# Attention and ternary feed-forward in one kernel: the last output products among the last heads, four score banks there, the last normalisation on VectorE, and a new order of all work

## The chip, the cores and the metric

One core of one Trainium2 chip runs the kernel; nothing is shared with other cores. The metric is the device time of one execution in microseconds. A profile of one execution gives the busy time of every engine: TensorE (PE, with its weight loads as PEld), VectorE (DVE), ScalarE (ACT), GpSimd (POOL) and SyncE (SP), which issues all transfers.

## What is computed

`x` is (4, 512, 512), four batches of 512 tokens. Cut to what matters:

```
xn  = layernorm(x)
q, k, v = xn @ wq, xn @ wk, xn @ wv       # 16 heads of 32, 8 key/value heads; q and k rotated (rope)
scores  = q k^T / sqrt(32) + maximum(block mask, causal mask)
attn    = softmax(scores) v @ wo
wu, wg, wd = ternary(W_up), ternary(W_gate), ternary(W_down)   # mean |W| times -1, 0 or 1
ffn     = (silu(xn @ wu^T) * (xn @ wg^T)) @ wd^T
out     = x + attn + ffn
```

The block selection takes the 8 best blocks of 4, that is, all of them, so the block mask is 0 everywhere, and with it the maximum of the two masks: every query sees all 512 keys, and the kernel computes no mask.

## The kernel before

Nearly every fp32 value goes through TensorE as a pair of fp16 numbers, high and low part. Activations and weights are scaled by powers of two; a projection adds three products (high-high, high-low, low-high) for each of four blocks of 128 columns, so that one tile of 128 tokens takes 12 matmuls. The ternary weights are fp8 and exact, so that a feed-forward product takes 8 matmuls.

**Slots.** After a start (the list `BEFORE`, lines 111 to 126: weights read, first layernorm, ternary weights, projections and row maxima of the first heads), the kernel runs 64 slots, one for each of 4 batches x 16 heads. A slot `n` does for head `n`: scores of key tiles 0 and 1 ("scores 0", into PSUM banks 0 and 1), two exponentials of these on ScalarE (`exp_act`, L729 to fp32, L732 to fp16), the low part of the probabilities on VectorE (`lo_part`, L987: fp32 minus fp16), then the same for key tiles 2 and 3 in the same two banks ("scores 1"), which wait until the exponentials of the first half have read them. The products with the values of head `n - 1` (`values_pe`, L1212 and L1215: 32 small matmuls) stand before "scores 1"; then ScalarE copies the output and the denominators to SBUF (`out_act`, L745), VectorE takes reciprocals (L1005), and GpSimd normalises and splits them (`attn_pool`, L533 to L538).

**The feed-forward beside it.** Chunk `c` of 64 (16 chunks of 128 hidden columns in each batch) is done beside head `n` with `chunk(n) = n + 1 + (number of EXTRA slots before n)`: up product into bank 2, gate product into bank 3 (L1177, 8 matmuls each), tanh on ScalarE (L740), two VectorE operations (L993, L1000), and GpSimd's split in two fp16 parts (`hidden_pool`, L545 and L548). Slots in `EXTRA` (L101) take a second chunk. So the last slots, 60 to 63 here, have no chunk. Four chunks make one quarter `k`; its four down products `("d", k, t)` (L1127, 8 matmuls each) follow at the offsets of `DOWN_AT` (L104) behind the slot of the quarter's last chunk (`slot_of`).

**Stages at places.** Everything else is a stage at one of seven places (0 to 6) of a slot, by the tables `BESIDE` (L44, the same for all batches) and `FIRST` (L78, batch 0 alone): `q`, `kv` projections (L1052), `khi`, `qhi` splits after the rotation, `kt`, `qt` transposes, `m` row maxima (a 96-row score product, L1091, then a VectorE maximum, L913; 32 for each group of 8 heads), `mrow` the maxima as rows (m_tok, L926 and L928, transposed at L1042, sent by SyncE into the stacked queries), `at` the transpose of four finished heads and its copy (L699), `w` the output projection of one token tile (L1152, 12 matmuls, then y at L948 and the store), `ln`, `xs`, `x` the layernorm of the next batch, `sign` and `tern` the two passes that make a quarter of a ternary weight (L714 on ScalarE, L849 on VectorE), `sum` the sums of magnitudes (L706 or L970, by `SUMS_DVE`), `womax` to `wolo` the preparation of wo. `TURNED_DVE` names the units of `kv` and `q` whose rotation VectorE does (L860 to L868); the others are copied by ScalarE (L654) and rotated by GpSimd (L509 to L515). All engines walk the same tables, each in its own program order; `LATER` and `LATER_BEFORE` move a kind of stage by some places on one engine. Nothing is moved at run time: each engine waits for semaphores in the order written.

**PSUM.** Banks 0 and 1 hold scores, 2 and 3 up and gate, 4 the values, and 5 to 7 (called a, b, c) rotate among the stages; in the start banks 0, 1 and 4 (d, e, f) are used by stages too.

**The end.** After slot 63 come the values of the last head, and the list `LAST` (L158): "early w", the first 9 of 12 matmuls for each of the four tiles of the output projection (36 matmuls); the transpose and copy of heads 60 to 63; then for each tile the last 3 matmuls, the sum into y and the store.

## Time and profile before

| | us |
|---|---|
| median of 3 executions | 769.15 |
| lowest, highest | 767.89, 771.24 |
| the profiled execution | 766.37 |
| its span | 764.6 |
| TensorE, VectorE busy | 694.0, 572.3 |
| ScalarE, GpSimd busy | 507.4, 493.4 |

Slots begin at 77 us (the first scores are issued at 77.5), so that 77 us are the start. Batches 0, 1, 2 and 3 begin at about 77, 254, 420 and 583 us, and the last head's scores are issued at about 738 us. Busy time is the time in which at least one instruction of the engine is under way. A matmul's end is modelled, and successive matmuls overlap in the timeline: eight of 512 columns start 1.73 us apart as a block, and are shown as 1.89 or 1.90. The granted clock is TensorE's, 1.00 being 2.4 GHz and 0.50 being 1.2 GHz; a value between is a mean over a stretch.

### The profile page before, as it was taken

How to read it: one execution, taken by the hardware profiler on the slowest of the kernel's cores; microseconds unless marked ns; L12 is line 12 of the kernel's file. 1: busy time of each engine (PE TensorE's matmuls, PEld its weight loads, DVE VectorE, ACT ScalarE, POOL GpSimd, SP SyncE). 2: the span in 40 equal slices, each digit the busy share in tenths (PEclk: the TensorE clock that was granted, in tenths of full speed). 3: DMA queues.
4: the chain of work that ended last, by engine and by line, in shares of the span. 5: the costliest groups of instructions: out<-in, count | busy, mean ns of one | idle time of the engine just before them, and what ended most of it. 6: DMA issues, size and time to landing. Idle time of an engine off the chain costs nothing.

```text
span 764.6 us, 14412 instructions
## 1 busy us (share of the span) xinstructions
PE 694.0 (91%) x5552; PEld 374.4 (49%) x5552; DVE 572.3 (75%) x844; ACT 507.4 (66%) x625; POOL 493.4 (65%) x626
## 2 busy tenths in 40 slices
PE   1965779889899999999999999999999999999867
PEld 1531444445545564555655565545655555545433
DVE  6899988886698868884489768884489668785561
ACT  3568677687785775556767676658767675456770
POOL 2220794799965597576976597577975696436730
PEclk9996898999999999999999999999999999999998
DMA  9930221001210100021000000030000000010001
GB/s 318 387 128 2 69 98 46 11 2 35 77 36 22 57 1 1 15 98 57 1 1 2 3 1 2 15 97 2 1 2 1 2 2 15 1 42 2 2 1 55
DMA packets 18467, 32.67 MB, mean 43 GB/s; under 512 B 2400, under 2 KB 3552, under 8 KB 18400
## 3 DMA queue, kind: packets, MB, share of 16 engines
q1 hardware_dynamic: 18400, 31.76, 12.1%
q8 instruction: 44, 0.72, 0.4%
q14 instruction: 23, 0.19, 0.1%
HBM read 27.43 MB, written 4.19 MB: 41 GB/s over the span
## 4 chain that ended last, share of the span: by engine, by line
PE 62%; POOL 17%; DVE 11%; issue 6%; ACT 3%; DMA 1%; DVEq 0%; SPq 0%; POOLq 0%; ACTq 0%
PE psum L1177 21%; PE psum L1127 11%; PE psum L1052 6%; PE psum L1152 5%; PE psum L1169 5%; PE psum L1091 5%; PE psum L1212 3%; PE psum L1042 3%; DVE mx L913 3%; POOL rope_b L509 2%; PE psum L1215 2%; POOL r L515 2%; POOL hid L545 2%; POOL r L514 2%; POOL hid L548 2%
## 5 line engine op out<-in xcount | busy, mean ns | idle before, releaser
L729 ACT ACTIVATE p<-psum,few 128x1024 f32<-128x1024 f32 x128 | 142.8, 1115 | 99.5 <-PE psum L1169 96.9
L987 DVE TENSOR_TENSOR pp<-p,pp 128x1024 f16<-128x1024 f32 x128 | 170.0, 1328 | 44.5 <-ACT pp L732 44.5
L913 DVE TENSOR_REDUCE mx<-psum 128x1 f32<-128x512 f32 x256 | 166.2, 680 | 31.4 <-PE psum L1091 31.0
L732 ACT ACTIVATE pp<-psum,few 128x1024 f16<-128x1024 f32 x128 | 142.0, 1109 | 0.0
L1177 PE MATMUL psum<-xn_t,t_up 128*128 128x512 f16 x512 | 131.0, 385 | 4.4 <-DVE t_up L849 4.4
L1177 PE MATMUL psum<-xn_t,t_gate 128*128 128x512 f16 x512 | 128.4, 379 | 0.0
L1127 PE MATMUL psum<-t_down,hid 128*128 128x512 fp8e4 x512 | 121.0, 379 | 3.5 <-POOL hid L548 2.1
L533 POOL TENSOR_TENSOR norm_s<-osb 128x128 f32<-128x128 f32 x64 | 30.3, 473 | 121.9 <-DVE rden L1005 121.9
L545 POOL TENSOR_TENSOR hid<-h,few 128x512 f16<-128x512 f32 x64 | 90.3, 1410 | 10.6 <-DVE h L1000 10.5
L1052 PE MATMUL psum<-w_qkv,xn_t 128*128 128x256 f16 (+1 forms) x576 | 94.8, 319 | 1.3 <-issue 1.1
L1091 PE MATMUL psum<-kst,stq 96*128 96x512 f16 x256 | 87.3, 395 | 6.7 <-DVE mx L913 3.0
L548 POOL TENSOR_TENSOR hid<-h,hid 128x512 f16<-128x512 f32 x64 | 79.9, 1248 | 5.0
L1177 PEld LDWEIGHTS psum<-xn_t,t_up 128*128 128x128 fp8e4 x512 | 49.5, 98 | 65.9 <-DVE t_up L849 5.3
L1169 PE MATMUL psum<-stq,kst 98*128 98x512 f16 x256 | 76.6, 380 | 4.0 <-ACT pp L732 3.4
L1127 PEld LDWEIGHTS psum<-t_down,hid 128*128 128x128 f16 x512 | 48.8, 98 | 61.1 <-POOL hid L548 4.1
L1177 PEld LDWEIGHTS psum<-xn_t,t_gate 128*128 128x128 fp8e4 x512 | 49.3, 97 | 58.1 <-issue 0.2
L1052 PEld LDWEIGHTS psum<-w_qkv,xn_t 128*128 128x128 f16 x576 | 57.6, 101 | 36.7 <-issue 6.0
L1000 DVE SCALAR_TENSOR_TENSOR h<-th,psum 128x512 f32<-128x512 f32 x64 | 43.7, 682 | 39.1 <-PE psum L1177 27.4
L1212 PE MATMUL psum<-va,pp 128*128 128x65 f16 x1024 | 61.4, 193 | 6.3 <-DVE pp L987 6.3
L520 POOL TENSOR_TENSOR tk<-r,tk 128x256 f16<-128x256 f32 x48 | 41.0, 856 | 33.3 <-ACT tk L614 33.0
L1212 PEld LDWEIGHTS psum<-va,pp 128*128 128x128 f16 x1024 | 50.7, 97 | 17.7 <-DVE pp L987 8.2
L1215 PE MATMUL psum<-va,pp 128*128 128x33 f16 x1024 | 59.3, 178 | 0.0
(126 smaller groups left out, 1016.4 us busy)
## 6 DMA issues: line engine op xcount, KB each, us to landing
x_in<-x SPq DMA_DIRECT2D x16, 256.0 KB, 3.5
y<-x SPq DMA_DIRECT2D x16, 256.0 KB, 3.5
out<-y SPq DMA_DIRECT2D x16, 256.0 KB, 2.1
hid<-w_up_t SPq DMA_DIRECT2D x2, 1024.0 KB, 9.0
pp<-w_down_t SPq DMA_DIRECT2D x2, 1024.0 KB, 11.5
pp<-wq SPq DMA_DIRECT2D x1, 1024.0 KB, 8.6
...
```

The source lines that it names most:

```text
L545: nc.gpsimd.tensor_tensor(hid[:, n % 8, 0, :], h32[:, n % 2, :], one[:].to_broadcast([P, D]), ALU.mult).then_inc(hid_done, 1)
L548: nc.gpsimd.tensor_tensor(hid[:, n % 8, 1, :], h32[:, n % 2, :], hid[:, n % 8, 0, :], ALU.subtract).then_inc(hid_done, 1)
L729: nc.scalar.activation(p32[:, half, :], scores, ACT.Exp, scale=SC)
L732: nc.scalar.activation(ph[:, n % 2, 2 * half:2 * half + 2, :].rearrange("p a n -> p (a n)"), scores, ACT.Exp, scale=SC).then_inc(exp_done, 1)
L913: nc.vector.tensor_reduce(mx[:, t, h:h + 1], psum[:, bank_of(stage), :], AX.X, ALU.max).then_inc(free[uses[stage][0]], 1)
L987: nc.vector.tensor_tensor(pl[:, n % 2, rows, :].rearrange("p a n -> p (a n)"), p32[:, half, :], ph[:, n % 2, rows, :].rearrange("p a n -> ...
L1052: m = nc.tensor.matmul(psum[:, bank_of(stage), 0:hi - lo], xn_t[:, b % 2, xp, c, t * P:(t + 1) * P], w_qkv[:, wp, c, lo:hi], start=k == 0, ...
L1091: nc.tensor.matmul(psum[:, bank_of(stage), :], stq[0:STK, h, t * P:(t + 1) * P], kst[0:STK, b % 2, h // 2, :], start=True, stop=True).then ...
L1127: m = nc.tensor.matmul(psum[:, bank_of(stage), :], hid[:, e % 8, i % 2, t * P:(t + 1) * P], t_down[:, e % ET, :], start=i == 0, stop=i == 7)
L1169: m = nc.tensor.matmul(psum[:, SCORES + k, :], kst[0:ROWS, b % 2, h // 2, kt * P:(kt + 1) * P], stq[0:ROWS, h, :], start=True, stop=True)
L1177: m = nc.tensor.matmul(psum[:, bank, :], w[:, c, e * P:(e + 1) * P], xn_t[:, b % 2, s_, c, :], start=k == 0, stop=k == 7)
L1212: nc.tensor.matmul(psum[:, OUT_BANK, at:end], ph[:, n % 2, kt, q_], v[:, kt, h // 2, :], start=kt == 0, stop=False)
```

## The change

1. **A table of each slot's order.** `SLOT` replaces the loops written out for each engine. On TensorE the order differs from before in one thing: "values" stands before the stages of place 2, not behind them. On VectorE `silu` stands behind place 1, not before it. On GpSimd the split of the hidden chunk stands behind place 4, not before it. ScalarE's order is the same.
2. **Four banks of scores in slots without a chunk** (`lone(n)`, slots 60 to 63): both halves of the scores are issued at the slot's beginning, the second half into banks 2 and 3. The first half waits for the first exponentials of the head before, not for all four.
3. **Output products of the last batch.** The 12 matmuls of a tile are cut in four groups `("c", t, c)` of three, one for each four heads `c`, and placed by the table `END` in slots 62 and 63 and behind them. Their banks are 6, 7, 0 and 1, held from the first group to the last. The copy of the last four heads' transpose is cut in two halves, with a semaphore `at_half` after the first.
4. **The last head** is normalised by VectorE out of PSUM (`last_head_dve`), without ScalarE's copy and without GpSimd.
5. **All laid out anew:** `BESIDE`, `FIRST`, `BEFORE`, `LATER`, `LATER_BEFORE`, `EXTRA`, `DOWN_AT`, `SUMS_DVE` and `TURNED_DVE` have new contents. The amount of work is the same but for what moves between engines: the rotation of one more unit and one more sum of magnitudes go from VectorE to the others.

```diff
-    3: {0: [("m", 0, 1, 11), ("m", 0, 1, 12), ("qhi", 0, 1, 3), ("m", 0, 1, 13)], 2: [("m", 0, 1, 14)],
-        5: [("m", 0, 1, 15)], 6: [("w", -1, 0), ("m", 0, 1, 16)]},
-    4: {0: [("m", 0, 1, 17), ("m", 0, 1, 18)], 2: [("m", 0, 1, 19)], 3: [("m", 0, 1, 20)], 5: [("m", 0, 1, 21),
-        ("qt", 0, 1, 3), ("ln", 1), ("w", -1, 2)], 6: [("xs", 1, 0), ("m", 0, 1, 22)]},
...
-    14: {0: [("m", 1, 0, 27), ("m", 1, 0, 28)], 2: [("m", 1, 0, 29), ("m", 1, 0, 30)], 3: [("m", 1, 0, 31)],
-        4: [("at", 0, 2)]},
-    15: {0: [("mrow", 1, 0)]},
...
+    3: {0: [("m", 0, 1, 14), ("m", 0, 1, 15)], 1: [("m", 0, 1, 16), ("m", 0, 1, 17)], 3: [("at", -1, 3),
+        ("m", 0, 1, 18)], 5: [("m", 0, 1, 19)]},
+    4: {0: [("m", 0, 1, 20)], 1: [("qt", 0, 1, 3), ("m", 0, 1, 21), ("ln", 1)], 3: [("w", -1, 1)], 6: [("w", -1, 2),
+        ("xs", 1, 0), ("m", 0, 1, 22)]},
...
+    14: {0: [("m", 1, 0, 27), ("m", 1, 0, 28)], 1: [("m", 1, 0, 29)], 2: [("m", 1, 0, 30)], 3: [("m", 1, 0, 31)]},
+    15: {0: [("mrow", 1, 0)], 1: [("at", 0, 2)]},
...
 FIRST = {
-    0: {0: [("m", 0, 0, 30)], 1: [("m", 0, 0, 31), ("mrow", 0, 2)], 2: [("sign", 2, 0), ("tern", 0, 1)],
-        3: [("tern", 2, 0), ("tern", 0, 3)]},
-    3: {3: [("sign", 0, 2)], 6: [("tern", 0, 2)]},
-    5: {3: [("sign", 2, 2)]},
-    6: {5: [("sign", 2, 1)]},
-    7: {0: [("tern", 2, 2)], 2: [("tern", 2, 1)]},
-    8: {3: [("sign", 1, 3)], 5: [("tern", 1, 3)]},
-    11: {5: [("sign", 2, 3)]},
-    12: {0: [("tern", 2, 3)], 6: [("womax",)]},
+    0: {0: [("tern", 2, 0), ("m", 0, 0, 31), ("mrow", 0, 2)], 1: [("tern", 1, 2)], 3: [("tern", 0, 2)]},
+    1: {1: [("sign", 2, 1)]},
+    4: {4: [("sign", 2, 2)]},
+    6: {4: [("sign", 1, 3)]},
+    7: {2: [("tern", 2, 1)], 5: [("tern", 2, 2)]},
+    9: {1: [("tern", 1, 3)]},
+    10: {5: [("sign", 2, 3)]},
+    11: {1: [("tern", 2, 3)]},
+    12: {6: [("womax",)]},
...
-SUMS_DVE = ((0, 1), (0, 2), (0, 3), (1, 0), (2, 1))
-TURNED_DVE = (("kv", 0, 0), ("kv", 0, 1), ("kv", 0, 2), ("kv", 0, 3), ("q", 0, 0, 2), ("q", 0, 0, 1), ("q", 0, 0, 0))
+SUMS_DVE = ((0, 1), (0, 3), (1, 0), (2, 0))
+TURNED_DVE = (("kv", 0, 0), ("kv", 0, 1), ("kv", 0, 2), ("kv", 0, 3), ("q", 0, 0, 0), ("q", 0, 0, 1))
...
-EXTRA = (13, 22, 54)
+EXTRA = (10, 11, 56)
...
-DOWN_AT = ((1, 4), (2, 1), (2, 5), (3, 5))
-
-LATER = {("ACT", "mrow"): 2, ("ACT", "up"): 2, ("ACT", "x"): 1, ("ACT", "xs"): 1, ("DVE", "up"): 2}
+DOWN_AT = ((1, 4), (2, 1), (2, 4), (3, 4))
+
+
+SLOT = {
+    "PE": ["scores 0", "up 0", 0, "up 1", 1, "values", 2, "scores 1", "gate 0", 3, "gate 1", 4, 5, 6],
+    "ACT": ["exp 0", 0, "tanh", 1, 2, "out", "exp 1", 3, 4, 5, 6],
+    "DVE": [0, "lo 0", 1, "silu", 2, "denominators", 3, "gate", "lo 1", 4, 5, 6],
+    "POOL": [0, 1, 2, "normalise", 3, 4, "hidden", 5, 6],
+}
+
+
+END = {
+    62: {3: [("c", 0, 0)]},
+    63: {0: [("c", 0, 1), ("c", 1, 0)], 4: [("c", 2, 0), ("c", 0, 2)], 5: [("c", 2, 2), ("c", 1, 2)],
+        6: [("c", 2, 1)]},
+    64: {0: [("c", 1, 1), ("c", 3, 0), ("at", 3, 3), ("c", 3, 2), ("c", 1, 3), ("c", 0, 3), ("w", 3, 0), ("w", 3, 1),
+        ("w", 3, 2), ("c", 3, 1), ("c", 2, 3), ("w", 3, 3), ("c", 3, 3)]},
+}
+
+LATER = {("ACT", "at"): 1, ("ACT", "khi"): 1, ("ACT", "mrow"): 2, ("ACT", "qhi"): 1, ("ACT", "xs"): 1,
+         ("DVE", "tern"): 1, ("DVE", "v"): 2, ("POOL", "gate"): 5, ("POOL", "kv"): 1, ("POOL", "q"): 1}
...
+def lone(n):
+
+    return chunk(n) >= B * ET
...
+        def scores_bank(n, half):
+            return UP_BANK if lone(n) and half == 1 else SCORES
...
+                turned_ = bank16(bank_of(stage)).rearrange("p (s n) -> p s n", s=2)
+                if (b, c) == (B - 1, C - 1):
+                    nc.scalar.copy(a_t[:, :, c, 0:S // 2], turned_[:, :, 0:S // 2]).then_inc(at_half, 1)
+                    nc.scalar.copy(a_t[:, :, c, S // 2:S], turned_[:, :, S // 2:S]).then_inc(free[uses[stage][0]], 1)
...
+        def last_head_dve(dve):
+            n = B * H - 1
+            j = n % 2
+            dve.wait_ge(pv_done, n + 1)
+            dve.wait_ge(attn_done, n)
+            o = psum[:, OUT_BANK, 0:T * VC].rearrange("p (t d) -> p t d", t=T)
+            hi, lo = (a_tok[:, (n // 4) % 2, k, :, n % 4 * HD:(n % 4 + 1) * HD] for k in range(2))
+            nc.vector.reciprocal(rden[:, j], o[:, :, 2 * HD:VC]).then_inc(rden_done, 1)
+            nc.vector.tensor_copy(norm_s[:], o[:, :, 0:HD]).then_inc(attn_step, 1)
+            dve.wait_ge(attn_step, 2 * n + 1)
+            nc.vector.tensor_tensor(norm_a[:], o[:, :, HD:2 * HD], norm_s[:], ALU.add).then_inc(attn_step, 1)
+            dve.wait_ge(rden_done, n + 1)
+            dve.wait_ge(attn_step, 2 * n + 2)
+            r = rden[:, j].to_broadcast([P, T, HD])
+            nc.vector.tensor_tensor(norm_s[:], norm_a[:], r, ALU.mult).then_inc(attn_step, 1)
+            nc.vector.tensor_tensor(hi, norm_a[:], r, ALU.mult).then_inc(attn_step, 1)
+            dve.wait_ge(attn_step, 2 * n + 4)
+            nc.vector.tensor_tensor(lo, norm_s[:], hi, ALU.subtract).then_inc(attn_done, 1)
...
+            if kind == "c":
+                t, c = at
+                if c == 0 and t >= 2:
+                    pe.wait_ge(exp_done, 2 * B * H - 1)
+                if c == 3 and t < 2:
+                    pe.wait_ge(at_half, 1)
                 else:
-                    output_product(stage, range(9, 3 * C))
-            if kind == "early w":
-                for c in range(3):
                     emptied(pe, ("at", B - 1, c))
-                for t in range(T):
-                    output_product(("w", B - 1, t), range(9))
+                output_product(("w", B - 1, t), range(3 * c, 3 * c + 3))
...
-            ge(pe, exp_done, 2 * n + half)
+            if lone(n - 1):
+                ge(pe, exp_done, 2 * n + half - 1)
+            elif lone(n) and half == 1:
+                pe.wait_ge(h32_ready, B * ET)
+            else:
+                ge(pe, exp_done, 2 * n + half)
```

The new `BEFORE` list orders the start so that slot 0 is reached with five ternary passes and eight sign passes done or issued (four and six before), and with row maxima 0 to 30 of the first group (0 to 29 before).

## Rows read from the trace of the kernel before

**Rows 1.** The page: busy us, share, instructions.

```profile
PE 694.0 (91%) x5552; PEld 374.4 (49%) x5552; DVE 572.3 (75%) x844; ACT 507.4 (66%) x625; POOL 493.4 (65%) x626
```

**Rows 2.** Stages: length, busy us (count) by engine, TensorE's clock, DMA share, GB/s.

```profile
0.00:77.00 77.00, 43.49 (x249) 23.54 (x250) 65.08 (x114) 47.80 (x54) 15.71 (x28) 0.89 0.58 207
77.00:254.00 177.00, 159.45 (x1249) 84.95 (x1249) 148.28 (x203) 126.84 (x153) 135.46 (x154) 0.96 0.14 43
254.00:420.00 166.00, 163.90 (x1337) 89.88 (x1337) 123.34 (x185) 111.58 (x145) 121.91 (x158) 1.00 0.08 27
420.00:583.00 163.00, 161.18 (x1353) 88.97 (x1351) 119.17 (x183) 112.47 (x147) 121.02 (x157) 1.00 0.05 14
583.00:741.00 158.00, 151.03 (x1279) 80.08 (x1277) 110.79 (x154) 104.62 (x125) 96.03 (x125) 1.00 0.02 8
741.00:764.60 23.60, 14.92 (x91) 7.00 (x90) 5.67 (x8) 4.08 (x6) 3.28 (x8) 0.85 0.12 44
```

**Rows 3.** The same columns, for two stretches of 20 us.

```profile
60.00:80.00 20.00, 12.99 (x47) 5.16 (x46) 18.09 (x29) 17.40 (x15) 2.28 (x3) 0.67 0.13 41
...
140.00:160.00 20.00, 16.41 (x130) 7.92 (x127) 17.55 (x31) 14.13 (x20) 15.10 (x16) 1.00 0.00 1
```

**Rows 4.** The chain of waits in batch 0: start, us, what.

```profile
127.27 1.61 DVE t_up L849
...
137.02 2.38 DVE stats L777 x4
```

**Rows 5.** Groups: operation, count | busy us, mean ns | idle before.

```profile
L913 DVE TENSOR_REDUCE mx<-psum 128x1 f32<-128x512 f32 x256 | 166.2, 680 | 31.4 <-PE psum L1091 31.0
...
L548 POOL TENSOR_TENSOR hid<-h,hid 128x512 f16<-128x512 f32 x64 | 79.9, 1248 | 5.0
...
L614 ACT CAST tk<-r 128x512 f16<-128x512 f32 x48 | 29.8, 623 | 20.3 <-POOL r L515 15.4 <-PE psum L1042 2.6 <-DVE r L868 2.1
...
L860 DVE TENSOR_TENSOR osb<-psum,cos_t 128x256 f32<-128x256 f32 x7 | 3.0, 422 | 3.2 <-PE psum L1052 3.0
...
L849 DVE SCALAR_TENSOR_TENSOR t_gate<-p,few,t_gate 128x2048 fp8e4<-128x2048 f32 x1 | 2.3, 2344 | 0.0
...
L970 DVE TENSOR_REDUCE sums<-a_t 128x1 f32<-128x2048 f32 x1 | 2.3, 2277 | 0.0
...
L714 ACT ACTIVATE t_gate<-y,few 128x2048 fp8e4<-128x2048 f32 x1 | 2.0, 2009 | 0.0
...
L868 DVE TENSOR_TENSOR r<-osb 128x128 f32<-128x128 f32 x7 | 2.0, 283 | 0.0
```

**Rows 6.** TensorE's waits from 77 to 97 us: us, times, longest.

```profile
PE psum L1042 <- DVE m_tok L928: 2.9, 1, 2.9
```

**Rows 7.** Timeline of the start: start, us, engine, operation, count, idle before.

```profile
68.69 3.24 PE L1177 MATMUL psum<-xn_t,t_up 128*128 128x512 f16 x8 [4.38 <-DVE t_up L849]
```

**Rows 8.** Timeline of heads 60 and 61.

```profile
720.03 0.61 PE L1169 MATMUL psum<-stq,kst 98*128 98x512 f16 x2 [0.48 <-ACT pp L732]
...
722.82 2.24 POOL L548 TENSOR_TENSOR hid<-h,hid 128x512 f16<-128x512 f32 x1
...
725.12 1.90 PE L1127 MATMUL psum<-t_down,hid 128*128 128x512 fp8e4 x8 [1.66 <-POOL hid L548]
...
727.49 1.11 ACT L729 ACTIVATE p<-psum,few 128x1024 f32<-128x1024 f32 x1 [1.88 <-PE psum L1169]
```

**Rows 9.** Timeline of the end.

```profile
744.16 1.45 DVE L987 TENSOR_TENSOR pp<-p,pp 128x1024 f16<-128x1024 f32 x1 [1.50 <-ACT pp L732]
...
745.67 0.40 PE L1212 MATMUL psum<-va,pp 128*128 128x65 f16 x4 [3.70 <-DVE pp L987]
...
757.25 1.01 ACT L699 COPY a_t<-psum 128x1024 f16<-128x1024 f16 x1 [9.63 <-PE psum L1042]
...
758.41 2.75 PE L1152 MATMUL psum<-w_o,a_t 128*128 128x512 f16 x12 [1.19 <-ACT a_t L699]
```

**Rows 10.** The chain of waits at the end.

```profile
747.21 9.56 PE psum L1152 x36
```

198 lines of the change are left out of this document (98 added, 100 removed), and 69 rows, old and new, of tables (BEFORE, BESIDE).

## The prediction, made before the changed kernel was run

> **What bounds the kernel now.** I read the page first, then the busy time by stage, then the chain of waits and the timeline of the stages where TensorE isn't busy. TensorE works 694.0 of 764.6 us [rows 1], so at most 70.6 us can go without less matmul work, and the change removes no matmul. The stages show where they lie [rows 2]: 33.5 us idle before the first scores (0 to 77), 17.5 in batch 0 (77 to 254), 2.1 and 1.8 in batches 1 and 2, 7.0 in batch 3, nearly all behind 720 us, and 8.7 after 741. Between 254 and 720 TensorE is the limit, and there an order can only lose or keep. In the start VectorE is the limit (65.1 of 77 us busy, 18.1 of 20 between 60 and 80, with ScalarE at 17.4 there [rows 2, 3]), and TensorE, often waiting, is granted 0.67 of its clock in that stretch, so that its work there is also slow. In batch 0 the chain goes through VectorE, a ternary pass and the next batch's layernorm statistics among it [rows 4]. At the end, heads 60 to 63 have no chunk of the feed-forward left: TensorE waits for exponentials, and after the last head come 36 output products in a row, one transpose, one copy and 12 more products [rows 8 to 10].
>
> **End, heads 60 to 63.** In the profile the sequence is: scores of head 60 at 720.03 (0.48 us after TensorE was ready), down product (15, 0) only at 725.12 because GpSimd's split of the last hidden chunk ended there, first exponential of head 61 at 727.49 after 1.88 us of ScalarE idle [rows 8]. The change moves the third extra chunk from slot 54 to 56, and with it the last of the four down products of quarter 14 from slot 58 to 59, behind the gate product of the last chunk. One such product is 8 matmuls, 1.73 us at full clock (1.90 with its pipeline [rows 8]). So the last chunk and GpSimd's split come 1.7 earlier, and so does head 61: -1.7. From there I walk the four-bank order. Slot 61: both scores (0.43 each), down product 1.73, then values (about 0.9: the last head's 1.54 at half rate, scaled by 1.90 to 3.24 for 8 matmuls [rows 7 to 9]) stand ahead of the copy of the output, so the second exponential starts 3.5 us after the first against 3.05 before: +0.45. Slot 62: the second half's scores are there already, the wait for them (0.43 us) goes: -0.4. Slot 63: the copy of the transposed heads 56 to 59 (1.01 us) now stands between its two exponentials and takes the cover of the same wait: 0. So four banks by themselves bring about nothing: ScalarE's own work (sixteen exponentials of 1.11 that overlap a little, 17; four small copies, 1.5; two copies of 1.01, 2: 20.5 us) nearly fills the 23.4 us from 720.7 to 744.1 [rows 8, 9], and the down products stand in the way of the rest. The bounds are -3 (all of ScalarE's waits gone) and +1 (the two lo parts crowd GpSimd's split, next paragraph). The values of the last head run 1.54 us from 745.67 to 747.21, after TensorE had waited 3.70 [rows 9, 10]; with output products between it does not wait that long and they take 0.9, so -0.6. Sum -2.3: they end at 744.9 of this execution's time.
>
> A row on GpSimd speaks against the denser order: its split of the hidden chunk took 2.24 us beside VectorE's lo parts, where the group's mean is 1.25 [rows 5, 8]. The Trainium skill (GPSIMD Engine Reference, "8. Key points") says that GpSimd shares its SBUF interfaces with VectorE, and contends with instructions that have two SBUF inputs, as the lo part has. The trace agrees (2.24 against 1.25). By it the split of the last chunk could cost 1.0 more; it is held up already before the change, so that the sum stays as it is.
>
> **End, after the last head.** Before: 17.4 us from 747.21 to 764.6. That is 36 products in 9.56 (0.266 each, where full clock gives about 0.216), transposes, a copy of 1.01, 12 products to 761.16, and 3.4 for the last sum, the store and the end [rows 9, 10]. After: each row tile's 12 products are cut into four groups of three, 16 in all, and eight of them stand in the slots of heads 62 and 63: (0,0) in 62, (0,1), (1,0), (2,0), (0,2), (2,2), (1,2), (2,1) in 63. That is 5.2 us at full clock, and TensorE is idle for some 10 us between 720 and 747. The last five of them wait for the scores' banks or for the copy of heads 56 to 59, both free before the last exponential ends. Two groups (1.3 us) cover the last head's normalising. VectorE's six operations there, three of them from PSUM, have as nearest rows 0.28 (128x128, SBUF) and 0.42 (128x256 from PSUM) [rows 5]; 6 x 0.28 and 0.2 of gaps are 1.9 (bounds 1.7 and 2.8; I take the row of their size). Transposes 0.5, half a copy 0.6 (half of 1.01 with its fixed part). So at +3.0 us the first products with the last columns start; group (3,2) is done by then, and five follow ((1,3), (0,3), (3,1), (2,3), (3,3)), 3.25 us: +6.3, and 0.5 for semaphores. With the same 3.4 behind, 10.2 against 17.4: -7.2. If all of TensorE's work behind the last head ran at the lower level, as 8 matmuls in 3.24 us do in the start [rows 7], its 24 products would cost 4.5 more, -2.7; if nothing is added for semaphores and normalising takes 1.7, -7.9. I take -7.2: with eight groups ahead of it TensorE is busy before the last head.
>
> The granted clock bears on this twice. After 3.70 us without work the last values show the half rate, and the stage from 741 has 0.85 of full clock [rows 2, 9]. The Trainium skill (TensorE: Matmul & The Clock Gate, "What's actually happening") says that the throttled state is the default and activity releases it. The trace agrees; by this rule every microsecond of wait that a new order adds is paid a second time in the work behind it, which is the slow rival below.
>
> **Start (to the first scores).** ScalarE gets more: one more sum of magnitudes (priced as a sign pass, which reads the same 2048 elements in 2.0), two more sign passes (2.0 each) and a small copy (0.4): +6.4 us. VectorE gives away one sum (2.27) and one of its seven rotations (two of 0.42, two of 0.28: 1.4) and takes one more ternary pass (2.34) and one maximum (0.6): -0.7 [rows 5]. GpSimd gains the rotation, hidden: it works 15.7 of 77 us [rows 2]. VectorE is the limit, so -0.7; of ScalarE's 6.4 some lies beside its own idle time (29 us in this stage, but only 2.6 between 60 and 80 [rows 2, 3]). Bounds for ScalarE: 0 and +6.4. I take +1.5, since only the last two passes can fall where it is full. Net +1.
>
> **Batch 0.** Three stalls are touched. The rows of maxima of heads 4 to 7: TensorE waited 2.9 us for them, as VectorE did two ternary passes first [rows 6]; now they stand ahead of all three of that slot: -2, the rest being given back, since GpSimd's rotation for the next transposes is late there anyway. A ternary pass leaves slot 3 and one leaves slot 12 (2.34 each), three maxima leave slot 4 (1.9), where the layernorm statistics stand: 6.5 us off VectorE where TensorE idles (3.6 of 20 us between 140 and 160 [rows 3]). In exchange two extra chunks stand in slots 10 and 11 instead of 13 and 22: 3.5 us of matmul each ahead of slot 12. Half of the 6.5, -3. Slot 1 gets 3.2 us more ScalarE work (a sign pass of 2.0 and two casts of 0.62): +1. The other 150 or so moved maxima, transposes and projections I cost at 0 (-3 to +4: 17.5 us of idle time bound the gain, one badly placed wait of two or three us in a head or two the loss). Net -4.
>
> **Batches 1 to 3 to 720.** 0, from -2 to +4: TensorE has about 6 us of idle time to give. `values` one place earlier waits for a lo part that is then 2 us old; `silu` one place later and the hidden split after place 4 are covered by TensorE's backlog. **Sum:** +1 - 4 + 0 - 2.3 - 7.2 = -12.5. The profiled execution is 766.4 us with 1.8 around its span, 2.8 below the median of the runs shown, 769.15; set against the median, 756.6. I say 756.5.
>
> **Rivals.** (1) Only the end gains, the new layout of start and batch 0 gives nothing or loses up to 3: -9.5 to -6.5, 761. For it: VectorE's work there hardly falls. (2) The layout gains more, as every stall of batch 0 is relaid: 8 us of its 17.5 and 3 of the start: -20, 749. For it: slots of batch 0 are evened out by both ternary passes and the extra chunks; against: GpSimd's first rotations stay as long. (3) Slower: ScalarE becomes the limit in the start. Place: the sign passes and sums before the first exponential and in slots 0 and 1, 6.4 + 3.2 - 2.0 (one sign pass less in slot 0) = 7.6 us more. If all of it is exposed, TensorE idles 7.6 us more, and the 26 us of its work in that stretch run at the half level: 8 matmuls 3.24 for 1.9, up to +10. With the end's -9.5 that is +8: 777. It decides from about 6 us exposed; against it are 29 us of ScalarE idle time. (4) The end doesn't do what it says: the groups between heads 62 and 63 delay the last exponentials by what they save, or the half clock holds: -2 to -4 there, -5 in all: 764.
>
> **How the numbers follow.** No change to be told is 0.5%, 3.8 us: 765.3 to 773.0. Forecast (751 to 760) 0.48; rival 1 0.22; rival 2 0.14; rival 4 0.10, of which a third above 765.3; rival 3 0.06, two thirds of it slower. Faster 0.90, same 0.06, slower 0.04. Range 748 to 765.
>
> **What would show it.** First scores at 77 to 79 us; the wait of 2.9 us for the rows of maxima gone; idle of TensorE in batch 0 some 13 us; down product (15, 0) at about 1.7 us less behind the scores of head 60's place; last values in 0.9 us and TensorE's clock near 1 from 720 on; behind them 10 us to the end of the span. Wrong would be: an end stage still above 14 us, or ScalarE busy without a gap from 50 to 90 with the first scores beyond 82.

## The result and the profile after

The changed kernel takes 744.33 us (median of 4 runs, 743.55 to 744.37) against 769.22 us (4 runs, 767.89 to 771.24): ratio 0.967, 95% interval 0.965 to 0.969. The forecast was 756.5 with a range of 748 to 765, so the sign was right and the size too small, by 12.2 us. Of these, 2.7 lie in the choice of base: the profiled execution of before was 2.8 us below its median, that of after (744.37) is at it. In spans the change is 764.6 to 742.6, -22.0 where -12.5 was summed. The other 9.5 us are a real miss. By the stages below, 8.9 of them lie in the start and the batches, that is, in the layout, and 0.6 behind head 60's scores.

The page of the kernel after, its row of busy times, which answers to [rows 1]:

```profile
PE 690.6 (93%) x5552; PEld 373.5 (50%) x5552; DVE 570.0 (77%) x844; ACT 506.4 (68%) x628; POOL 494.3 (67%) x626
```

TensorE's idle time fell from 70.6 to 52.0 us, and its busy time by 3.4 with the same matmuls. To see where, I cut both executions at the same events, to within 0.5 us: first scores, first scores of slots 16, 32, 48 and 60, end of the last values, end. First the kernel before, in the columns of [rows 2] (length, busy us and count of PE, PEld, DVE, ACT, POOL, granted clock, DMA):

```profile
0.00:77.46 77.46, 43.95 (x253) 23.88 (x253) 65.11 (x115) 48.26 (x54) 16.16 (x28) 0.89 0.58 206
77.46:262.50 185.04, 166.92 (x1313) 88.58 (x1311) 156.27 (x213) 131.86 (x159) 138.30 (x159) 0.96 0.15 47
262.50:437.00 174.50, 172.29 (x1409) 94.41 (x1410) 128.40 (x194) 117.19 (x151) 127.33 (x165) 1.00 0.06 20
437.00:606.20 169.20, 167.37 (x1387) 92.03 (x1386) 125.37 (x192) 116.70 (x150) 124.45 (x162) 1.00 0.04 14
606.20:720.03 113.83, 112.61 (x917) 59.87 (x914) 79.17 (x113) 72.27 (x88) 72.29 (x93) 1.00 0.03 11
720.03:747.21 27.18, 18.08 (x225) 10.26 (x226) 15.09 (x18) 19.72 (x22) 13.23 (x20) 0.94 0.01 1
747.21:764.60 17.39, 12.76 (x57) 5.39 (x54) 2.91 (x5) 1.39 (x2) 1.64 (x4) 0.89 0.16 60
```

Then the kernel after:

```profile
0.00:72.88 72.88, 46.14 (x253) 24.47 (x254) 60.76 (x113) 51.70 (x58) 16.52 (x31) 0.86 0.65 233
72.88:260.00 187.12, 168.78 (x1336) 89.59 (x1334) 160.01 (x214) 129.91 (x159) 144.25 (x162) 0.97 0.13 41
260.00:428.60 168.60, 168.34 (x1385) 92.89 (x1386) 124.78 (x189) 115.90 (x150) 122.54 (x162) 0.99 0.06 20
428.60:595.60 167.00, 166.83 (x1386) 92.03 (x1385) 126.17 (x191) 115.98 (x150) 124.50 (x162) 1.00 0.04 14
595.60:708.13 112.53, 112.53 (x916) 60.05 (x915) 80.01 (x113) 72.30 (x88) 74.19 (x94) 1.00 0.03 11
708.13:732.75 24.62, 21.99 (x250) 12.08 (x249) 14.14 (x18) 19.55 (x22) 12.27 (x19) 1.00 0.01 1
732.75:742.60 9.85, 5.96 (x32) 2.43 (x30) 4.17 (x10) 1.07 (x2) 0.00 (x0) 0.99 0.28 106
```

The lengths differ by -4.6, +2.1, -5.9, -2.2, -1.3, -2.6 and -7.5. The count of matmuls tells that the second and third can't be read alone: after has 23 more in batch 0 and 24 fewer in batch 1, since both early extra chunks now stand in batch 0 (one chunk is 24 matmuls, 24 x 0.216 = 5.2 us). Corrected for that, batch 0 gains 3.1 and batch 1 0.7. How far one execution can be trusted differs by stage. In the profiles of the seven kernels that are alike up to slot 53 (after and six of the runs below), the first scores lie at 71.7 to 73.7 us, slots 0 to 15 take 181.9 to 186.5 us, and slots 32 to 47 take 166.9 in each. So the gain of batch 0 by itself is no larger than the spread of its stretch; those behind slot 32 are sure. From slot 16 to 60 TensorE's idle time fell from 5.3 to 0.4 us.

The end in the timeline of after (start, us, engine, operation, idle before), answering to [rows 8 to 10]:

```profile
711.05 1.90 PE L1175 MATMUL psum<-t_down,hid 128*128 128x512 fp8e4 x8 [1.01 <-POOL hid L582]
...
731.66 0.30 PE L1265 MATMUL psum<-va,pp 128*128 128x65 f16 x4 [0.52 <-DVE pp L1018]
...
732.58 1.46 PE L1200 MATMUL psum<-w_o,a_t 128*128 128x512 f16 x6
732.77 0.18 DVE L1045 RECIPROCAL rden<-psum 128x4 f32<-128x4 f32 x1 [1.17 <-PE psum L1268]
...
734.09 0.29 DVE L1055 TENSOR_TENSOR va<-norm_s,va 128x128 f16<-128x128 f32 x1
...
734.44 0.62 PE L1088 MATMUL psum<-identity,va 128*128 128x128 f16 x8 [0.40 <-DVE va L1055]
...
734.89 4.25 PE L1200 MATMUL psum<-w_o,a_t 128*128 128x512 f16 x18
735.10 0.58 ACT L731 COPY a_t<-psum 128x512 f16<-128x512 f16 x1 [4.75 <-PE psum L1088]
...
737.24 2.73 DVE L979 SCALAR_TENSOR_TENSOR y<-psum,few,y 128x512 f32<-128x512 f32 x4 [2.86 <-PE psum L1200]
738.02 2.31 SPq L483 DMA_DIRECT2D out<-y  x4
```

Of the 36 products of [rows 10], 24 are done ahead of the last values, 6 stand ahead of the transposes and 6 among the 18 behind them. TensorE is idle for 0.4 us behind the last values instead of 1.2, and the 18 products at 734.89 run 0.236 each, where the 36 took 0.266.

### The profile page after: what moved, and what is told of

Its sections match the earlier page's. It is cut to its first block, busy times and chain, and to the rows that moved or that the text cites. A ratio compares the mean times of both kernels' runs of the same rounds, so it can differ in the third digit from the quotient of the medians.

```text
span 742.6 us, 14417 instructions
## 1 busy us (share of the span) xinstructions
PE 690.6 (93%) x5552; PEld 373.5 (50%) x5552; DVE 570.0 (77%) x844; ACT 506.4 (68%) x628; POOL 494.3 (67%) x626
## 4 chain that ended last, share of the span: by engine, by line
PE 74%; POOL 9%; DVE 8%; issue 5%; ACT 2%; DMA 1%; SPq 0%; DVEq 0%; POOLq 0%; ACTq 0%
PE psum L1230 26%; PE psum L1175 12%; PE psum L1098 8%; PE psum L1137 6%; PE psum L1222 6%; PE psum L1200 4%; PE psum L1088 4%; PE psum L1265 4%; PE psum L1268 3%; DVE mx L944 2%; POOL r L548 1%; POOL hid L582 1%; POOL hid L579 1%; DVE pp L1018 1%; POOL rope_a L543 1%
## 5 line engine op out<-in xcount | busy, mean ns | idle before, releaser
L1018 DVE TENSOR_TENSOR pp<-p,pp 128x1024 f16<-128x1024 f32 x128 | 173.5, 1355 | 48.3 <-ACT pp L767 48.0
L1230 PE MATMUL psum<-xn_t,t_up 128*128 128x512 f16 x512 | 133.0, 387 | 5.7 <-DVE t_up L880 3.8
L1098 PE MATMUL psum<-w_qkv,xn_t 128*128 128x256 f16 (+1 forms) x576 | 93.0, 317 | 1.9 <-issue 1.8
L579 POOL TENSOR_TENSOR hid<-h,few 128x512 f16<-128x512 f32 x64 | 83.6, 1306 | 12.5 <-DVE h L1031 11.7
L582 POOL TENSOR_TENSOR hid<-h,hid 128x512 f16<-128x512 f32 x64 | 81.6, 1275 | 5.0
L554 POOL TENSOR_TENSOR tk<-r,tk 128x256 f16<-128x256 f32 x48 | 39.0, 819 | 32.7 <-ACT tk L644 32.2
```

Source lines behind the costliest of these rows:

```text
L579: nc.gpsimd.tensor_tensor(hid[:, n % 8, 0, :], h32[:, n % 2, :], one[:].to_broadcast([P, D]), ALU.mult).then_inc(hid_done, 1)
L582: nc.gpsimd.tensor_tensor(hid[:, n % 8, 1, :], h32[:, n % 2, :], hid[:, n % 8, 0, :], ALU.subtract).then_inc(hid_done, 1)
L1018: nc.vector.tensor_tensor(pl[:, n % 2, rows, :].rearrange("p a n -> p (a n)"), p32[:, half, :], ph[:, n % 2, rows, :].rearrange("p a n -> ...
L1098: m = nc.tensor.matmul(psum[:, bank_of(stage), 0:hi - lo], xn_t[:, b % 2, xp, c, t * P:(t + 1) * P], w_qkv[:, wp, c, lo:hi], start=k == 0, ...
L1230: m = nc.tensor.matmul(psum[:, bank, :], w[:, c, e * P:(e + 1) * P], xn_t[:, b % 2, s_, c, :], start=k == 0, stop=k == 7)
```

## Experiments

Each ratio is to the kernel before, with its 95% interval. The start of a run varies by up to 2 us from one execution to the next, and batch 0 by up to 4.6 (see above), so beside the whole time I compare stretches between slots (first exponential of one slot to that of another), those behind slot 32 above all. "After" is the changed kernel.

### 1. The parts of the change, apart

**end_only**: the new end on the old layout (tables, start, extra slots, order in the slots).

```diff
-BESIDE, FIRST, BEFORE, SUMS_DVE, TURNED_DVE, EXTRA, DOWN_AT, LATER, LATER_BEFORE, SLOT = (new)
+BESIDE, FIRST, BEFORE, SUMS_DVE, TURNED_DVE, EXTRA, DOWN_AT, LATER, LATER_BEFORE, SLOT = (old)
```

> The new end (four score banks, output products spread, last head on VectorE) on the layout and slot order of the kernel before. Theory A: the 25 us are a sum of parts that hardly touch each other, and the end is worth what the stage accounting shows (2.5 us between the scores of head 60 and the last values, 7.5 behind them), of which some 1.5 hang on the third extra chunk's slot: 8 to 9 us faster than before, 760.5. Theory B: the end gains mostly because the new layout brings the last heads in a better state: 4 us or less. Behind the last values 9.8 us either way; before the scores of head 60 nothing changes (720.0 us).

762.2 us, 0.992 (0.989 to 0.994). The tail is as short as in after, 9.8 us, but heads 60 to 63 take 22.5 us between their first exponentials instead of 18.5. The waits of TensorE there:

```profile
PE psum L1173 <- ACT a_t L732: 2.7, 1, 2.7
PE psum L1173 <- POOL hid L580: 2.5, 1, 2.5
```

With the old table the copy of heads 56 to 59 meets a down product. The old place of the third extra chunk (slot 54) is in this run too. On this layout the new end is worth 3.8 us of span (764.6 to 760.8), as theory B had it, and 6.1 by the medians (768.27 for before in the same round). Ahead of head 60 the two profiled executions differ by 0.3 us, so that 3.8 is the better measure.

**layout_only**: the new layout with the old end.

```diff
-    62: {3: [("c", 0, 0)]},
-    63: {0: [("c", 0, 1), ("c", 1, 0)], 4: ...
+    64: {0: [("c", t, c) for t in range(4) for c in range(3)] + ...
-            return UP_BANK if lone(n) and half == 1 else SCORES
+            return SCORES
...
-            last_head_dve(dve)
+            denominators(dve, B * H - 1)
```

> The new layout and slot order with the old end: two score banks, all 12 groups' early products behind the last values, the last head by ScalarE's copy and GpSimd, one copy of the last transpose. Theory A: 744.3 + 9 = 753.5, and the scores of head 60 at 708 us as in the changed kernel. Theory B (end and layout depend on each other): 749 or 758. Theory C, by the prediction's own terms for the layout (-3): 766.

753.79 us, 0.981 (0.978 to 0.983). The time is that of theory A; theory C, the prediction's own terms, is refuted. So the layout alone gives 12.0 us of span (14.5 by the medians) and the end, on it, 10.0 (9.5). I had summed 4.7 for the layout (start, batches, extra slot 56) and 7.8 for the rest.

**old_work**: after, with VectorE given back its fifth sum and seventh rotation.

```diff
-SUMS_DVE = ((0, 1), (0, 3), (1, 0), (2, 0))
-TURNED_DVE = (("kv", 0, 0), ("kv", 0, 1), ("kv", 0, 2), ("kv", 0, 3), ("q", 0, 0, 0), ("q", 0, 0, 1))
+SUMS_DVE = ((0, 1), (0, 2), (0, 3), (1, 0), (2, 1))
+TURNED_DVE = (("kv", 0, 0), ("kv", 0, 1), ("kv", 0, 2), ("kv", 0, 3), ("q", 0, 0, 2), ("q", 0, 0, 1), ("q", 0, 0, 0))
```

> The changed kernel, but VectorE keeps the sum of magnitudes and the rotation that the change gave to the other engines (five sums and seven rotations, as before); same order otherwise. Theory A: VectorE is the limit up to the first scores, so its 2.3 + 1.5 us come back there: first scores at 76.0 to 76.7 instead of 72.9, total 747.5. Theory B: it is the order of the start that counts, not these 3.8 us: first scores within 1 us of 72.9, total 744 to 745.5.

746.61 us, 0.971 (0.969 to 0.973). In the profiled execution the first scores are at 77.5 in place of 72.9, with 3.7 us more of VectorE work ahead of them (64.5 against 60.8): 2.27 for the sum, 0.42 + 0.41 + 0.29 + 0.28 for the rotation. Every later stretch is as in after, and the span is 4.1 longer. That execution is the slowest of the four, though; by the medians the edit costs 2.3. So VectorE's work does set the start, and these two pieces are worth between 2.3 and 4.1 us.

**old_start**: after, with the old start (order, shares and what is left for slots 0 to 15).

```diff
-BEFORE, LATER_BEFORE, SUMS_DVE, TURNED_DVE, FIRST = (new)
+BEFORE, LATER_BEFORE, SUMS_DVE, TURNED_DVE, FIRST = (old)
```

> The changed kernel with the start of the kernel before (its list of start stages, its offsets there, its share of sums and rotations, its ternary passes of batch 0). Theory A: the start's order gave 4.6 us at the first scores: first scores at 77.5 again, total 749 to 751. Theory B: VectorE's lighter queue only hands the wait to batch 0, where ternary passes come later: first scores at 77.5 but total within 1.5 us of 744.3.

754.11 us, 0.981 (0.979 to 0.984): 9.8 worse than after, of which only 2.6 are there at the first exponential. The rest is lost in batch 0, 190.6 us to slot 16 against 183.0, with 16 matmuls more that the old start leaves undone. Neither theory had that much.

**old_beside**: after, with the old table, extra slots, down places and delays.

```diff
-BESIDE, EXTRA, DOWN_AT, LATER = (new)
+BESIDE, EXTRA, DOWN_AT, LATER = (old)
```

> The changed kernel with the tables of the slots of the kernel before (stages beside the heads, extra chunks at 13, 22, 54, offsets), but the new start and end. Theory A: batches 0 to 3 lose what they gained, 3 in batch 0 and 4 in batches 1 to 3, and 1.5 at the end: 752 to 753, first scores at 72.9. Theory B: the gain of the slots is smaller and comes from the start's better order being carried on: 747 or less.

765.5 us (10 runs), 0.997 (0.995 to 0.999): nearly all is gone, where 8 to 9 us were the most that was expected. TensorE's wait for the rows of maxima in slot 0, 5.2 us in after, is 9.5 here (waits from 77 to 270 us):

```profile
PE psum L1088 <- DVE m_tok L959: 10.5, 3, 9.5
```

### 2. Why the parts don't add up

**old_b0** and **old_b123**: after, with the old table in batch 0 alone, and in batches 1 to 3 alone; all else new.

```diff
-    for pos, stages in BESIDE.get(h, {}).items():
+    table = BESIDE if b > 0 else OLD_BESIDE      # old_b123: if b == 0
+    for pos, stages in table.get(h, {}).items():
```

> The changed kernel with the old table of the next batch's work (BESIDE) in batch 0 alone (slots 0 to 15). Theory: the new start and the new table of batch 0 gain only together, since the old table meets the new start's ternary passes and rotations at other places: 6 to 8 us lost by slot 32, 751 to 753. Rival: the new table is worth the same in each batch, and most of what the old tables cost came from the extra chunks and the delays that went with them: 1 to 2 us lost, 745.5 to 747.

> The changed kernel with the old table of the next batch's work (BESIDE) in batches 1 to 3 alone (slots 16 to 63). From slot 32 to 60 kernels with the new tables took 279.6 us and those with the old ones 283.2. Theory: the table by itself is worth that, 1.8 us a batch: 4 to 5 us, 748.5 to 750, seen as TensorE waiting for VectorE in each batch. Rival: it is the old delays of the stages (LATER) or the down products' places that cost it: within 1 us, 744.5 to 745.5.

old_b0: 754.17 us, 0.980 (0.977 to 0.983). old_b123: 761.02 us, 0.990 (0.987 to 0.992), 16.7 worse than after where 4 to 5 were expected. Both expectations for it were wrong, and old_b0 lost 9.8 where the theory had 6 to 8. Batch 2 (first exponential of slot 32 to that of slot 48) in after, and then in old_b123:

```profile
429.20:596.00 166.80, 166.63 (x1385) 91.99 (x1384) 125.97 (x191) 115.95 (x150) 124.30 (x162) 1.00 0.04 14
```

```profile
434.90:608.40 173.50, 168.69 (x1385) 92.11 (x1384) 125.39 (x191) 116.35 (x150) 123.92 (x162) 0.99 0.04 14
```

The same instructions take 6.7 us longer, and 4.6 of that is TensorE's idle time (4.8 in place of 0.2). The kernel before, with the same table and its own delays, takes 169.0 there, and old_beside 168.7. So in batch 2 the old table costs some 2 us with the old delays and places of the down products, and 6.7 with the new ones: the table fits them. Which of the two it is, `LATER` or `DOWN_AT`, no run tells. In batch 0 the old table is 11.0 us slower than the new one (194.0 against 183.0 to slot 16).

**old_extra** and **old_extra_gate0**: after with the extra chunks in slots 13, 22 and 54; the second also without the delay of GpSimd's split.

```diff
-EXTRA = (10, 11, 56)
+EXTRA = (13, 22, 54)
-         ("DVE", "tern"): 1, ("DVE", "v"): 2, ("POOL", "gate"): 5, ("POOL", "kv"): 1, ("POOL", "q"): 1}
+         ("DVE", "tern"): 1, ("DVE", "v"): 2, ("POOL", "kv"): 1, ("POOL", "q"): 1}      # old_extra_gate0 only
```

> The changed kernel with the extra chunks in slots 13, 22 and 54 as before, not in 10, 11 and 56. Theory A: the two early extra chunks fill TensorE's idle time in batch 0, and the late one sets the last head's start: idle time of TensorE in batch 0 up by 2 to 3 us and 1.7 at the end, 748.5. Theory B: only the end's 1.7 counts: 746.

> The changed kernel with the extra chunks back in slots 13, 22 and 54, and with GpSimd's split of an extra hidden chunk no longer five places later. With the delay the run took 761.8 us and TensorE waited 4.6 us in slot 14 for GpSimd's hidden chunk. Theory: the delay of five places is tied to where the extra chunks stand: with 13 the extra chunk is the last of its quarter and the down product of slot 14 meets the late split, with 10 and 11 it never is. Then without the delay the 4.6 us wait is gone and the run ends near 757. Rival: the wait comes from too much work of GpSimd or VectorE around slot 14 whatever the place of the split: 761 to 762.

761.8 us, 0.991 (0.989 to 0.993), and 756.43 us, 0.983 (0.981 to 0.985). The timeline of old_extra in slot 14:

```profile
248.75 3.59 PE L1175 MATMUL psum<-t_down,hid 128*128 128x512 fp8e4 x8 [4.58 <-POOL hid L582]
```

and slots 12 to 16 of old_extra, then of old_extra_gate0:

```profile
214.67:263.39 48.72, 43.13 (x318) 21.24 (x317) 36.72 (x56) 27.25 (x31) 23.37 (x29) 0.93 0.12 43
```

```profile
212.46:254.84 42.38, 40.47 (x318) 20.58 (x317) 38.44 (x56) 27.21 (x31) 23.40 (x29) 1.00 0.14 49
```

The wait is gone with the delay, as its theory said: the extra chunk of slot 13 is the last of its quarter, so that the down product meets the late split. In this execution a wait of 4.6 us cost 6.3: 3.7 of idle time and 2.7 of busy time, since the granted clock fell to 0.93 in this stretch, and the eight products behind the wait took 3.59 us instead of 1.90. What is left of the loss is 12.1 us by the medians and 9.6 by the spans: 4.0 by slot 32 (TensorE is idle for 5.7 us between 16 and 32, where after has 0.2), 1.8 from there to slot 60, and 3.8 from head 60 on. It goes with the places of the chunks; but old_extra_gate0 differs from after in the delay too, and no run has the new places without the delay.

**before_extra**: the kernel before with the new extra slots alone.

```diff
-EXTRA = (13, 22, 54)
+EXTRA = (10, 11, 56)
```

> The kernel before with one line changed: extra chunks in slots 10, 11 and 56 instead of 13, 22 and 54. Putting 13, 22 and 54 back into the changed kernel cost 17.5 us. Theory A: the two early extra chunks fill idle time of TensorE in batch 0 whatever the tables: 6 us or more faster than before, 762. Theory B: the places of the extra chunks and the tables were laid out for each other, and either without the other loses: no faster than before, 769 to 775, with new waits of down products for GpSimd's split in slots 10 to 16.

767.63 us (12 runs), 0.998 (0.997 to 1.000): nothing that can be told, and so not theory A's 6 us. The same edit is worth 17.5 us on the new tables with their delays.

### 3. Meant to be better

**rows_first**: rows of maxima ahead of two of the start's ternary passes, for which TensorE waits 5.2 us in slot 0 of after. **later_q_rows**: that, and the first transposes of the next heads' queries moved from slot 0, place 5, to slot 1, place 2, with the maxima behind them.

```diff
-    0: {0: [("tern", 2, 0), ("m", 0, 0, 31), ("mrow", 0, 2)], 1: [("tern", 1, 2)], 3: [("tern", 0, 2)]},
+    0: {0: [("m", 0, 0, 31), ("mrow", 0, 2), ("tern", 0, 1), ("tern", 1, 1)], 1: [("tern", 2, 0)], 3: [("tern", 1, 2)]},
...
-        ("q", 0, 1, 3)], 5: [("qt", 0, 1, 0)]},      # this and the next: later_q_rows only
+        ("q", 0, 1, 3)]},
+    1: {2: [("qt", 0, 1, 0)], 3: [("m", 0, 1, 0), ("m", 0, 1, 1), ("qt", 0, 1, 1)], ...
```

> A version meant to be better: in the changed kernel TensorE waits 5.2 us in slot 0 for the rows of maxima of heads 4 to 7, since VectorE does two ternary passes first. Here those two passes stand behind the rows, and the three of slot 0 one or two places later. Theory A: the wait shrinks to under 1 us and the total by 2 to 3: 742. Theory B: GpSimd's rotations and the transposes that wait for them (2.0 us next) take what is freed, or the late ternary passes make the up product of slot 3 wait: 744 to 746.

> Meant to be better than the changed kernel. Rows of maxima ahead of the two ternary passes that delay them by 5.2 us in slot 0, and the transposes of the next heads' queries (which then waited 7.5 us for GpSimd's rotation) moved from slot 0 to slot 1, place 2, with seven maxima behind them moved by one or two places. Theory: both waits go and TensorE gets 3 to 5 us back in slots 0 and 1, of which VectorE and the batch 0 work behind them give some back: 741 to 743. Rival: VectorE's list is what bounds slots 0 to 6, the waits only move to a later slot: 744 to 746.

746.02 us, 0.970 (0.968 to 0.972), as theory B had it, and 753.67 us, 0.980 (0.977 to 0.984), which neither theory had. TensorE's longest wait from 78 to 125 us in after, then in rows_first:

```profile
PE psum L1088 <- DVE m_tok L959: 5.2, 1, 5.2
```

```profile
PE psum L1088 <- POOL tk L554: 7.5, 1, 7.5
```

VectorE's wait was hiding one for GpSimd's rotation. In later_q_rows both are short (2.0 and 3.1 us), but three more of 1.5, 0.8 and 1.3 us follow, for exponentials, for a copy of the queries and for a maximum, and the clock stays low between them. Its stretch from 98 to 118 us in after, then in later_q_rows:

```profile
98.00:118.00 20.00, 18.24 (x179) 9.54 (x177) 18.73 (x27) 16.89 (x21) 17.37 (x23) 1.00 0.11 40
```

```profile
98.00:118.00 20.00, 17.61 (x84) 7.09 (x85) 15.95 (x21) 12.82 (x16) 14.92 (x20) 0.59 0.14 54
```

The second stretch has 0.50 up to 114 us:

```profile
94.00:114.00 20.00, 14.70 (x45) 5.60 (x46) 12.45 (x16) 12.94 (x17) 17.87 (x22) 0.50 0.16 59
```

From 98 to 118 us TensorE is busy 17.6 of 20 us against 18.2, but at a granted clock of 0.59 it does 84 matmuls in place of 179. The order with the shorter waits is 9.3 us slower, and busy time alone would not have shown it.

**pe_slot**: after, with TensorE's values back behind place 2 of a slot.

```diff
-    "PE": ["scores 0", "up 0", 0, "up 1", 1, "values", 2, "scores 1", "gate 0", 3, "gate 1", 4, 5, 6],
+    "PE": ["scores 0", "up 0", 0, "up 1", 1, 2, "values", "scores 1", "gate 0", 3, "gate 1", 4, 5, 6],
```

> The changed kernel with TensorE's old order within a slot (values behind the stages of place 2). Theory A: the place of values doesn't matter where TensorE has a backlog: within 1 us of 744.3. Theory B: it is part of how the tables fit: 746 or more.

746.73 us, 0.972 (0.970 to 0.974). From slot 32 to 60 281.5 us against 279.6, in the whole 2.4, so theory B.

### 4. The end

**ex_10_11_54**: after with its third extra chunk in slot 54.

```diff
-EXTRA = (10, 11, 56)
+EXTRA = (10, 11, 54)
```

> The changed kernel with its third extra chunk in slot 54 as before, the first two where the change puts them. Theory A, by the prediction: the last chunk and the down product behind it come 1.7 us later at the end: 746. Theory B: it also upsets the down products of slots 54 to 59: 748 or more. Either way the other 12 to 15 us that old_extra lost would be those of slots 13 and 22.

747.62 us, 0.972 (0.970 to 0.975). First exponential of head 60 to the last values 27.8 us against 24.0, so 3.8 in this stretch and 3.3 in all, where I had priced one down product, 1.7. But old_extra has its third chunk in slot 54 as well, and takes 26.1 there, 2.1 more than after. From head 60 on the order of both is the same, and so are the waits; the difference is one down product behind the same wait, first in ex_10_11_54 and then in old_extra:

```profile
711.16 3.45 PE L1175 MATMUL psum<-t_down,hid 128*128 128x512 fp8e4 x8 [2.54 <-POOL hid L582]
```

```profile
727.06 1.90 PE L1175 MATMUL psum<-t_down,hid 128*128 128x512 fp8e4 x8 [2.54 <-POOL hid L582]
```

The granted clock is 0.50 in the first and 1.00 in the second. So the place of the chunk is worth 2.1 at the same clock, near the 1.7 of the forecast, and the low clock 1.7 on top where it comes.

**four_banks_b** and **two_banks_b**: tile 2 of the products behind the last exponentials, with four banks for the scores and with two.

```diff
-    63: {0: [("c", 0, 1), ("c", 1, 0)], 4: [("c", 2, 0), ("c", 0, 2)], 5: [("c", 2, 2), ("c", 1, 2)], ...
+    63: {0: [("c", 0, 1), ("c", 1, 0)], 4: [("c", 0, 2), ("c", 1, 2)]},
-            return UP_BANK if lone(n) and half == 1 else SCORES      # from here: two_banks_b only
+            return SCORES
```

> The changed kernel, but only five of the output products' groups ahead of the last values, those of tiles 0 and 1; the first groups of tiles 2 and 3 wait for the last exponentials. It is the partner of two_banks_b. Three groups (1.95 us) more stand behind the last values: 744.3 + 2 = 746.3 if TensorE is the limit there (theory A); 745 if VectorE's and ScalarE's chain covers them (theory B).

> As four_banks_b, with the scores of heads 60 to 63 in two banks and the second half issued behind the values, as before the change. Theory A, the prediction's: four banks by themselves bring about nothing: within 0.7 us of four_banks_b. Theory B: they take 0.4 us of ScalarE's wait from each of four heads and more where a down product stood in the way: 2 us slower than four_banks_b.

746.14 us, 0.970 (0.968 to 0.973), and 747.54 us (6 runs), 0.973 (0.970 to 0.975): the intervals overlap. The stretch from head 60's first exponential to the last values is 24.0 and 25.3 us, so the banks give 1.3 there. The wait that comes back with two, from 708 us on:

```profile
PE psum L1216 <- ACT pp L766: 2.3, 3, 1.3
```

Behind the last values it is the other way round, 12.7 us with four banks and 11.1 with two, so that from head 60 to the end the pair takes 36.7 and 36.4. The reason is the clock behind the wait for the last values, which is 2.1 us with four banks and 2.2 with two. The nine products behind the values, first with four banks and then with two:

```profile
730.18 3.76 PE L1199 MATMUL psum<-w_o,a_t 128*128 128x512 f16 x9
```

```profile
734.49 2.10 PE L1199 MATMUL psum<-w_o,a_t 128*128 128x512 f16 x9
```

So in this pair nothing of the 1.3 is left at the end, and the medians, 1.4 apart, can't tell. A second pair, layout_only and products_last, has no products ahead of the last values and differs there in the banks alone: 25.4 and 23.4 us to the last values, at the same low clock behind them. So four banks give 1.3 to 2.0 us up to the last values.

**products_last**: all eight early groups of products behind the last values.

```diff
-    62: {3: [("c", 0, 0)]},
-    63: {0: [("c", 0, 1), ("c", 1, 0)], 4: ...
+    64: {0: [("c", t, c) for t in range(4) for c in range(3)] + [("at", 3, 3), ("c", 0, 3), ("c", 1, 3), ...
```

> The changed kernel with all eight groups of output products that stand in the slots of heads 62 and 63 put behind the last head's values. Theory (the prediction's sum): 24 products at full clock go behind the last head, 5.2 us, of which up to 1 comes back as the last exponentials have less in their way: 4 to 5 us slower than the changed kernel, 748.5 to 749.5, span behind the last values 14 to 15 us and the last values no later than 24 us behind the first exponential of head 60. Rival: the groups also keep TensorE's clock up; without them the last values take 1.5 us and part of the 36 products run at half rate: 6 to 8 us slower, 751 to 752.

751.35 us, 0.976 (0.974 to 0.978), 7.0 slower than after (6.2 from head 60 on in the profiled executions): the rival's 6 to 8. Its timeline:

```profile
729.99 0.40 PE L1262 MATMUL psum<-va,pp 128*128 128x65 f16 x4 [3.88 <-DVE pp L1015]
...
731.37 9.46 PE L1197 MATMUL psum<-w_o,a_t 128*128 128x512 f16 x36
...
731.76 0.15 PEld L1197 LDWEIGHTS psum<-w_o,a_t 128*128 128x128 f16 x1 [0.28 <-issue]
732.18 0.15 PEld L1197 LDWEIGHTS psum<-w_o,a_t 128*128 128x128 f16 x1 [0.28 <-issue]
...
734.32 0.15 PEld L1197 LDWEIGHTS psum<-w_o,a_t 128*128 128x128 f16 x1 [0.28 <-issue]
```

The weight loads tell the pace of the products: 0.43 us apart up to 734.3, twice the 0.216 of full clock. Eight at 0.43 and 28 at 0.216 are 9.5, the 9.46 of the row. Behind the last values that makes 16.6 us against 9.9: 5.2 for the 24 products and 1.7 for the lower clock. Ahead of them 0.6 comes back, though the values themselves take 1.5 against 1.1: the groups in the slots had cost the last heads that much.

**pool_last**: the last head copied by ScalarE and normalised by GpSimd.

```diff
-            last_head_dve(dve)
+            denominators(dve, B * H - 1)
...
+            attn_pool(pool, B * H - 1)
+            out_act(act, B * H - 1)
```

> The changed kernel with the last head normalised as the other heads are: its output copied by ScalarE, multiplied by GpSimd. Theory: ScalarE's copy and two GpSimd operations in place of VectorE's six take about 2.5 us against the 1.6 measured; the two groups of products that cover them (1.3 us) don't cover the rest, so 0.8 to 1.2 us slower, 745.2 to 745.6. Rival: the queues' handovers between three engines cost more than the operations: 2 us and over, 746.5. If within 0.3 us of the changed kernel, the products cover it.

746.6 us, 0.970 (0.968 to 0.972). From the end of the last values to the end 10.7 us against 9.9, so +0.9, as its theory said. The profiled execution is 4.1 longer, and the other 3.2 of that lie ahead of slot 32 (432.4 against 429.2), where this edit can't act: that is the spread between executions. The 2.3 between the medians, which alone would speak for the rival, is likely to have some of it too. GpSimd's last multiplication and the transposes:

```profile
738.02 0.43 POOL L572 TENSOR_TENSOR va<-norm_a,va 128x128 f16<-128x128 f32 x1
738.50 0.62 PE L1090 MATMUL psum<-identity,va 128*128 128x128 f16 x8 [1.25 <-POOL va L572]
```

Of the kernels run here none is faster than the changed one.

## Why the prediction was right at the end and wrong in the layout

**The failed step: the start, +1, measured -4.6** (first scores 77.46 to 72.88). I named VectorE as the limit, rightly, and the four terms that I summed for it came as priced: one sum (-2.3), one rotation (-1.5), one ternary pass (+2.3) and one maximum (+0.7) are -0.7. But VectorE works 65.1 us up to the first scores before and 60.8 after, 4.3 less. The rest are terms that I had at nothing: the silu and gate of the first chunk (1.4) stood ahead of the first scores and now stand behind them, since the start's list goes on behind the first scores; and operations of the same size took less (those on h 2.8 to 2.1, on w_qkv 5.8 to 4.8). With the old start in the changed kernel (old_start) these take 2.8 and 5.8 again, so that it comes with the order; what beside them slows them was not taken apart. The +1.5 for ScalarE was wrong too: it does 3.4 more up to the first scores, and they come 4.6 earlier all the same.

**Batch 0, -4, measured -3.1, but not as argued.** The term is near, within a spread of some 4 us of this stretch; two of its reasons fell. "The wait of 2.9 us gone": it is 5.2 us, as two ternary passes were carried over from the start and stand ahead of the rows of maxima. "Idle some 13 us": it is 18.3, with one chunk more done in the time.

**The second failed step: batches 1 to 3, 0, measured -4.2.** "An order can only lose or keep" was false by the numbers it stood on: there were 5.3 us of idle time, and 4.9 of them went. Where a stage has idle time, a new order can take it all; my range there, -2 to +4, leaned the wrong way. Part 2 shows that the table and its delays and places do it together, and neither alone.

**Heads 60 to 63, -2.3, measured -2.6.** The down product (15, 0) comes 2.9 us behind head 60's scores in place of 5.1, the sign I gave, and moving the extra chunk is worth 2.1 at the same clock (old_extra), near the 1.7. The last values take 1.1 in place of 1.5, as forecast. Two terms were wrong and nearly cancel: four banks, which I had at 0, give 1.3 to 2.0 up to the last values, since ScalarE's waits for the second half of the scores go; and the eight groups between heads 62 and 63, which I had at 0 too, cost 1.1 (products_last: 0.6 earlier to the end of the last values, though these take 0.5 longer). That the sum is right to 0.3 us is luck in part.

**After the last head, -7.2, measured -7.5.** The chain was as walked: products with the last columns released 3.0 us behind the last values (forecast 3.0), finished at 6.4 (6.8), end at 9.9 (10.2). Normalising took 1.6 us in place of 1.9. The row of 0.28 us for 128x128 was the right one also from PSUM (0.26 and 0.29). The granted clock held, at 1.00 and 0.99 in the last two stages. The bound in which a low clock took 2.7 back didn't come true here, but it was no idle one: with the groups behind the last values (products_last) it costs 1.7, and with three of them behind (four_banks_b) 1.7 as well. That every microsecond of wait is paid a second time in the work behind it, as I wrote, does not hold: behind its wait of 2.2 us two_banks_b paid nothing.

**The chances.** Rival 2, that the layout gains more (-20, 749), was the nearest, and I gave it 0.14. It had 8 us in batch 0, where 3 came, and nothing in batches 1 to 3, where 4 did. The range ended at 748, above the result. Of 12.0 us that the layout gives alone (layout_only) I had 4.7, since I priced its parts one by one, as if they could be added. They can't. On the old kernel the new extra slots give 0.2% (before_extra); on the new one the old slots cost 17.5 us. old_start and old_beside, which between them undo nearly all of the layout, cost 9.8 and 21.2 us one at a time, where undoing both (end_only against after) costs 17.9.

**What stays open.** Which entries fit each other was not taken apart further: in batches 1 to 3 the delays and the down products' places were changed together, and the new extra slots were never run without GpSimd's delay. The runs show that table, start, delays and extra slots lose their value apart from each other, and for one pair (extra slot 13 and GpSimd's delay of five places) why.
